# Moving the second LayerNorm out of the attention windows and into the groups that read its rows back

## The chip, the cores and the metric

The kernel runs on one core of a Trainium2 chip. The metric is device microseconds of one execution, the median of the runs shown. A core has five engines with a queue of their own each, taken in order: TensorE (PE, with its weight loads as PEld), VectorE (DVE), ScalarE (ACT), GpSimd (POOL) and SyncE (SP), which here issues nearly all transfers between the chip's memory and SBUF. Engines wait for each other through semaphores.

## The reference

For 16 batches of 128 rows of 512 numbers (cut to what matters):

```python
x = x + tanh(g_xattn[0]) * xattn(layernorm(x), ctx, ctx, gamma)   # 8 heads, softmax over 512 positions
x = x + tanh(g_ffn[0]) * ffn(layernorm(x), ...)                   # the second LayerNorm: mean and variance over the 512
# ffn: h = u @ down_w + down_b; logits = u @ router_w + router_b - cost; top 2 of 8 experts, softmax of the two;
#      out = sum of gate * expert(h) + 0.1 * shared(h); out @ up_w + up_b + gelu(u) @ core_w + core_b
def _layernorm(x, axis=-1, eps=1e-05):
    m = jnp.mean(x, axis=axis, keepdims=True)
    v = jnp.var(x, axis=axis, keepdims=True)
    return (x - m) / jnp.sqrt(v + eps)
```

## The kernel before

It is one program in two parts that overlap at their seam. **Attention** goes by windows `w` = -1 to 17, one batch to a window, and each batch is in work for several windows: in window `w` PE computes the scores of batch `w` (`nat`, 16 blocks) and, seven steps of eight behind, its transposed scores (`st`, into the three banks of `ring`) and the products with the values (`pv`). DVE takes 16 maxima a window (`mx`, line 716), ACT the exponentials (line 641). Windows 4 to 13 are a hardware loop; the others are unrolled. A batch `b` has its denominators' reciprocal (`recip`) in window `b+2`: the sums `U` go to memory, come back as `dc`, `recip` makes `rc`, which goes to memory and comes back spread out as `rd`. POOL then makes `att` and `x1` (the batch's new rows, in `ao`). In window `b+3` comes the second LayerNorm of these rows: DVE does `xstats` and `xaggr` (placed behind the 7th and 8th maximum, `PLACED`), POOL does `xnegm`, `xveps`, `xrstd`, `u` (the normalised rows, in `un`) and `x1t` (the rows plus a bias); SP stores `un` to `u_rows` and `ao` to `x_rows`.

**The second part** (`ffn`) works on four groups `r` of four batches. For a group SP loads its four normalised tiles as one 1 MB transfer into `ub[r]` (tile `XA`, or `u` for `r` = 2; `load_u`), PE transposes them (`uT`, four blocks of 128 columns `i` with four transposes each), then come the router's logits (`lg`, `lt`), the down projection (`h`), the routing on DVE (`lred` to `su`; `G` is the gates' table, which PE's transpose `gt` needs), the shared expert (`a`, `y`), the core product (`core`), and on POOL the scattering of rows (`sc`). After the four groups come 43 blocks of expert work and the output.

The seam is written by hand: `places` puts pieces of group 0 on PE behind given `pv` steps of batch 15, in windows 16 and 17; DVE's `set_up` (the copies `uf` of the transposed rows, then memsets and constant terms, then `lpc`) stands ahead of `recip` of batch 14, `select_0` and `low_0` stand ahead of later jobs; POOL has the casts `uhp` there. `late` holds what is left of batch 15's rows. The names that the change touches are these functions, `dve_small`, `pool_jobs`, `last_x1`, `last_u` and `last_norm`.

## Time and profile before

| | |
|---|---|
| median of 3 runs | 713.09 us (712.41 to 714.76) |
| the profiled execution | 715.21 us, of which the profile's span is 713.4 us |
| busy share of the span | PE 93%, ACT 74%, DVE 72%, POOL 65% |
| attention windows | about 11 to 348 us of the span |
| seam and the four groups | about 348 to 472 us |
| expert blocks and output | about 472 to 713 us |

The span is cut by the profiler's first and last instruction; 1.8 us of the execution lie around it. Busy shares are means over these three stages, which have different limits: in attention PE, ACT and DVE are all busy more than nine tenths of a window, in the expert blocks PE alone is.

### The profile page before, as it was taken

The numbers are of one execution on the slowest core, as the hardware profiler recorded it, in microseconds if no ns is written. First come the engines' busy times: TensorE is split into PE (matmuls) and PEld (weight loads), VectorE is DVE, ScalarE is ACT, GpSimd is POOL, SyncE is SP. The second block draws the span as 40 slices with busy tenths as digits, with TensorE's granted clock in tenths as the row PEclk, the third lists the DMA queues.
The fourth block names the chain that finished last, engine by engine and source line by source line (L and its number), as shares of the span: only waits on it lengthen the run. The fifth ranks groups of instructions, "written<-read, shape, count | busy, mean of one in ns | idle before, by whom it ended". The sixth has DMA issues, their size and how long they took to land.

```text
span 713.4 us, 20683 instructions
## 1 busy us (share of the span) xinstructions
PE 663.6 (93%) x6005; PEld 353.1 (49%) x6005; DVE 512.6 (72%) x859; ACT 530.9 (74%) x1125; POOL 465.6 (65%) x464
## 2 busy tenths in 40 slices
PE   1799999999999999999999898879999999999998
PEld 0122223223333333322345554458989999998744
DVE  4989999989999999999769666564344444344456
ACT  2389998989899999999888467348777677777411
POOL 3557798887898888886947622404666665675722
PEclk9999999999999999999999999989999999999999
DMA  6655575665666566555335652548988888686587
GB/s 203 210 161 171 183 250 181 193 205 189 202 202 208 171 217 203 184 189 178 113 117 168 232 173 93 176 116 145 177 113 139 120 125 124 97 117 96 59 285 255
DMA packets 128176, 120.15 MB, mean 168 GB/s; under 512 B 64100, under 2 KB 97636, under 8 KB 128104
## 3 DMA queue, kind: packets, MB, share of 16 engines
q1 hardware_dynamic: 114680, 104.09, 50.4%
q0 software_dynamic: 12192, 14.16, 12.6%
q10 hardware_dynamic: 1232, 0.98, 0.4%
q8 instruction: 40, 0.66, 0.4%
q14 instruction: 32, 0.26, 0.1%
HBM read 60.25 MB, written 49.10 MB: 153 GB/s over the span
## 4 chain that ended last, share of the span: by engine, by line
PE 72%; DVE 9%; issue 6%; DMA 5%; SPq 3%; ACT 3%; POOL 1%; DVEq 0%; ACTq 0%
PE EH L1331 24%; PE Y L1331 15%; PE pv L570 13%; PE ring L557 9%; DVE mx L716 6%; PE nat L545 5%; ACT P L641 2%; DMA k_scratch<-khl 1%; SPq L404 1%; DVE statx L697 1%; POOL y_sums L2229 1%; PE ring L589 1%; DMA q_scratch<-qhl 1%; PE ring L580 1%; DMA den_scratch<-U 1%
## 5 line engine op out<-in xcount | busy, mean ns | idle before, releaser
L716 DVE TENSOR_REDUCE mx<-nat 128x2 f32<-128x1024 f32 x256 | 296.7, 1212 | 23.4 <-PE nat L545 22.5
L641 ACT ACTIVATE P<-ring 128x512 f32<-128x512 f32 x512 | 279.4, 603 | 20.2 <-PE ring L557 10.4
L2229 POOL DMA_INDIRECT y_sums<-ysb,to x74 | 124.2, 1679 | 92.0 <-DVE ysb L2163 74.5
L570 PE MATMUL pv<-P,VT 128*32 128x256 f32 x2048 | 158.9, 394 | 0.4
L545 PE MATMUL nat<-KS,QS 48*128 48x512 f16 x512 | 112.2, 398 | 24.1 <-DMA QS<-q_scratch 13.4
L557 PE MATMUL ring<-QS,KS 49*128 49x512 f16 x512 | 124.3, 392 | 8.3 <-ACT P L641 8.2
L1331 PE MATMUL EH<-XA,whi 128*128 128x256 f16 (+1 forms) x688 | 104.6, 258 | 0.0
L1331 PE MATMUL Y<-whi,u 128*128 x592 | 104.0, 273 | 0.1
L570 PEld LDWEIGHTS pv<-P,VT 128*32 128x32 f32 x2048 | 44.1, 109 | 92.1 <-issue 45.1
L2113 DVE TENSOR_TENSOR u<-X,u 128x512 f16<-128x512 f32 x62 | 42.7, 689 | 64.9 <-ACT u L1737 64.0
L557 PEld LDWEIGHTS ring<-QS,KS 49*128 49x128 f16 x512 | 32.5, 93 | 112.1 <-ACT P L641 95.1
L1331 PE MATMUL EH<-XA,wlo 128*128 128x256 f16 (+1 forms) x344 | 84.5, 258 | 0.0
L1331 PE MATMUL Y<-wlo,u 128*128 x296 | 80.7, 273 | 0.0
L1731 ACT ACTIVATE X<-EH,bcur 128x256 f32<-128x256 f32 x124 | 63.2, 559 | 16.1 <-PE EH L1331 10.4
L1331 PEld LDWEIGHTS EH<-XA,whi 128*128 x688 | 64.0, 98 | 6.0
L1331 PEld LDWEIGHTS Y<-whi,u 128*128 128x128 f16 x592 | 57.9, 98 | 7.1 <-issue 0.3
L545 PEld LDWEIGHTS nat<-KS,QS 48*128 48x128 f16 x512 | 26.1, 95 | 37.8 <-DVE mx L716 22.4
L1737 ACT CAST u<-X 128x512 f16<-128x512 f32 x62 | 38.3, 618 | 5.2
L1331 PEld LDWEIGHTS EH<-XA,wlo 128*128 x344 | 33.6, 98 | 2.9
L1331 PEld LDWEIGHTS Y<-wlo,u 128*128 128x128 f16 x296 | 28.9, 98 | 3.2
L1745 ACT CAST uh<-Y 128x256 f16<-128x256 f32 x16 | 6.0, 372 | 31.4 <-PE Y L1580 31.4
L2163 DVE TENSOR_TENSOR ysb<-Y,gcur 128x512 f32<-128x512 f32 x29 | 19.9, 688 | 12.8 <-PE Y L1331 8.8
(282 smaller groups left out, 1035.5 us busy)
## 6 DMA issues: line engine op xcount, KB each, us to landing
XA<-in_wall SPq DMA_DIRECT2D x8, 800.0 KB, 4.4
u<-in_wall SPq DMA_DIRECT2D x8, 800.0 KB, 4.4
...
```

The costliest lines, as they stand in the source:

```text
L404: sp.dma_start(dst[HALF * a:HALF * a + K_QK, g, :, :], src).then_inc(t_stk[g][b % 2].sem, 16)
L545: m = pe.matmul(nat[k % 2][:, a, :], QS[i][r, g, n, q0:q0 + P], KS[i][r, g, n, :], start=True, stop=True)
L557: pe.matmul(ring[place[key] % 3][:, :], KS[i][r, g, n, lb * P:lb * P + P], QS[i][r, g, n, :], start=True, stop=True).then_inc(t_ring.sem, 1)
L570: m = pe.matmul(pv[32 * j:32 * j + 32, q], VT[i][:, lb, g, j, :], Pb[4 * (s % 2) + j][:, q], start=(lb == 0 and half == 0), stop=(lb == 3) ...
L641: act.activation(Pb[4 * (s % 2) + j][:, :], bank[:, :], ACT.Exp).then_inc(t_use.sem, 1)
L716: dve.tensor_reduce(mx[:, k // 8, :, k % 8], nat[k % 2][:, :, :], AX.X, ALU.max).then_inc(t_max.sem, 1)
L1331: m = pe.matmul(dst, l, r, start=first and n == 0, stop=last and n == 2, skip_group_check=skip)
L1731: m = act.activation(af[j % 2][:, tile, :], EH[j % 2][:, n, s * BLK:(s + 1) * BLK], ACT.Gelu, bias=bcur[:, j % 2, tile:tile + 1], scale=bc ...
L1737: act.copy(ah[j % 2][:, 2 * n:2 * n + 2, :], af[j % 2][:, 2 * n:2 * n + 2, :]).then_inc(t_ah.sem, 1)
L2113: dve.tensor_tensor(al[j % 2][:, 2 * n:2 * n + 2, :], af[j % 2][:, 2 * n:2 * n + 2, :], ah[j % 2][:, 2 * n:2 * n + 2, :], ALU.subtract).th ...
L2163: dve.tensor_tensor(ysb[j % 2][:, :, :], EY[j % 2], gcur[:, j % 4, :].unsqueeze(2).broadcast_to([P, 2, LAT]), ALU.mult).then_inc(t_dve.sem, 1)
L2229: pool.indirect_dma_start(out=ysum[:, :], out_offset=bass.IndirectOffsetOnAxis(ap=to[:, j % 2, a:a + 1], axis=0), in_=ysb[j % 2][:, a, :], ...
```

## The change

Attention stores `ao` itself (the raw rows after `x1`) to `u_rows`, and a tile `xb` with the bias added to `x_rows`. `xstats`, `xaggr`, `xnegm`, `xveps`, `xrstd` and `u` are gone from the windows. For each group two new functions do the normalisation after its load: `row_stats(r)` on DVE (four `bn_stats`, four `bn_aggr`) and `normed(r)` on POOL (three operations on 128x4 numbers, then four on 128x512, in place). PE's `uT` now waits for `normed`'s four tiles and no longer for the load alone; group 0's transposes stand two `pv` steps later. `select_0` is merged into `low_0`, and all four `uhp` stand together.

```diff
@@ dve_small, pool_jobs
-               ([(w - 3, "xstats"), (w - 3, "xaggr")] if w >= 3 else []) + \
-            jobs += [(w - 3, n) for n in ("xnegm", "xveps", "xrstd", "u", "x1t")]
+            jobs.append((w - 3, "x1t"))
@@ attention, sync
-                ck.wait(t_pool, s, "u")
-                sp.dma_start(us[ck.index(s)], un[:, :]).then_inc(t_us.sem, 16)
+                ck.wait(t_pool, s, "x1")
+                sp.dma_start(us[ck.index(s)], ao[s % 2][:, :]).then_inc(t_us.sem, 16)
                 ck.wait(t_pool, s, "x1t")
-                sp.dma_start(x1s[ck.index(s)], ao[s % 2][:, :]).then_inc(t_st.sem, 16)
+                sp.dma_start(x1s[ck.index(s)], xb[:, :]).then_inc(t_st.sem, 16)
@@ attention, vector
-        PLACED = {1: ("stats",), 2: ("aggr",), 5: ("recip",), 6: ("xstats",), 7: ("xaggr",)}
+        PLACED = {1: ("stats",), 2: ("aggr",), 5: ("recip",)}
...
@@ attention, gpsimd
             elif what == "x1t":
-                ck.wait(t_pool, b, "u")
-                done(pool.tensor_tensor(ao[i][:, :], ao[i][:, :], keep["tb"][:, :], ALU.add))
+                ck.wait(t_pool, b, "x1")
+                ck.wait(t_st, b - 1)
+                done(pool.tensor_tensor(xb[:, :], ao[i][:, :], keep["tb"][:, :], ALU.add))
...
@@ ffn, tensor
             if name == "uT":
-                if i == 0:
-                    wait(pe, t_uu[r % 2], r)
                 for t in range(G4):
+                    if i == 0:
+                        wait(pe, t_nu, r, t)
                     m = pe.transpose(dst[:, t * P:t * P + P], ub[r][:, t, i * P:i * P + P], ident)
...
-        places = {(B - 1, "pv", 0): lambda: rows_0(0, 2), (B - 1, "pv", 1): lambda: rows_0(2, LB), (B - 1, "pv", 3): logits_0,
+        places = {(B - 1, "pv", 2): lambda: rows_0(0, 2), (B - 1, "pv", 3): lambda: rows_0(2, LB), (B - 1, "pv", 4): logits_0,
@@ ffn, vector
+        def row_stats(r):
+            wait(dve, t_uu[r % 2], r)
+            if r == 0:
+                dve.wait_ge(t_zp.sem, 1)
+            for t in range(G4):
+                wait(dve, t_mv, r - 1, t)
+                dve.bn_stats(sx[:, t, :], ub[r][:, t, :]).then_inc(t_sx.sem, 1)
+            for t in range(G4):
+                wait(dve, t_sx, r, t)
+                if t == 0:
+                    wait(dve, t_ln, r - 1, "veps")
+                dve.bn_aggr(mv[:, t, :], sx[:, t, :]).then_inc(t_mv.sem, 1)
...
         def set_up():
+            row_stats(0)
             ends["early"](dve)
...
-        def select_0():
+        def low_0():
             for o in ops_0[LB + 1:upto((0, "r", "dz"))]:
                 do(*o)
-
-        def low_0():
+            row_stats(1)
             dve.wait_ge(t_in2.sem, t_in2.value)
...
-                    if o == (1, "r", "ms"):
-                        ends["late"]["vector"]()
+                    if o == (1, "gl", 1):
+                        row_stats(2)
+                    elif o == (1, "core", 0):
+                        row_stats(3)
...
@@ ffn, gpsimd
+        def normed(r):
+            wait(pool, t_mv, r, G4 - 1)
...
+            pool.tensor_scalar(ln[:, :, 0], mv[:, :, 0], -1.0, None, ALU.mult).then_inc(t_ln.sem, 1)
+            pool.tensor_scalar(ln[:, :, 1], mv[:, :, 1], EPS, None, ALU.add).then_inc(t_ln.sem, 1)
...
+            pool.tensor_tensor(ln[:, :, 2], ln[:, :, 1], cst[:, K_PH:K_PH + 1].broadcast_to([P, G4]), ALU.pow).then_inc(t_ln.sem, 1)
...
+            for t in range(G4):
+                pool.tensor_scalar(ub[r][:, t, :], ub[r][:, t, :], ln[:, t, 0:1], ln[:, t, 2:3], ALU.add, ALU.mult).then_inc(t_nu.sem, 1)
...
             last_rows, last_norm = ends["late"]["gpsimd"]
+            normed(1)
...
                         last_norm()
+                        normed(2)
+                    elif o == (2, "sc", 0):
+                        normed(3)
...
-        return {(1, "whi"): output_bias, (B - 3, "xnegm"): some(("uhp", 0), ("uhp", 1)),
-                (B - 2, "att"): some(("uhp", 2), ("uhp", 3))}, rest
+        return {(1, "whi"): output_bias, (B - 3, "x1t"): lambda: normed(0), (B - 2, "att"): some("uhp")}, rest
```

The order of instructions shows what this does at the seam. First DVE, from the last maxima (`mx`) of attention on; `statx` and `mvx` are `xstats` and `xaggr` of batch 13, `uf` the copies of group 0's transposed rows, `lp<-Y` is `lpc`, `rc<-dc` the reciprocal of batch 14. Before:

```order
L716 TENSOR_REDUCE mx<-nat 128x2 x8
L697 BN_STATS statx<-ao 128x6
L701 BN_AGGR mvx<-statx 128x2
L1998 COPY uf<-Y 128x512 x4
L2061 MEMSET u 128x640
```

And in the change:

```order
L709 TENSOR_REDUCE mx<-nat 128x2 x10
L2044 BN_STATS lp<-XA 128x6 x4
L2049 BN_AGGR mv<-lp 128x2 x4
L1983 COPY uf<-Y 128x512 x4
L2060 MEMSET u 128x640
```

One pair for batch 13 has become four pairs for group 0, still ahead of the copies `uf`; the memsets, the constant terms and `recip` of batch 14 stand behind `uf` as they did.

On POOL at the same place, `tn<-U` to `tn<-tn,ao` are batch 14's sums, `ao<-tn,rd` its `att`, and `uh<-uf` the casts `uhp`. Before:

```order
L745 TENSOR_TENSOR tn<-tn,ao 128x512
L2169 TENSOR_SCALAR uh<-uf 128x512 x2
L756 TENSOR_SCALAR lnx<-mvx 128x1
L758 TENSOR_SCALAR lnx<-mvx 128x1
L761 TENSOR_TENSOR lnx<-lnx,cst 128x1
L765 TENSOR_SCALAR un<-ao,lnx 128x512
L768 TENSOR_TENSOR ao<-ao,tb 128x512
L2169 TENSOR_SCALAR uh<-uf 128x512 x2
L749 TENSOR_TENSOR ao<-tn,rd 128x512
```

And in the change, up to the same `att` and on to `normed(1)`:

```order
L733 TENSOR_TENSOR tn<-tn,ao 128x512
L2204 TENSOR_SCALAR ln<-mv 128x4
L2205 TENSOR_SCALAR ln<-mv 128x4
L2207 TENSOR_TENSOR ln<-ln,cst 128x4
L2210 TENSOR_SCALAR XA<-XA,ln 128x512 x4
L745 TENSOR_TENSOR xb<-ao,tb 128x512
L2169 TENSOR_SCALAR uh<-uf 128x512 x4
L737 TENSOR_TENSOR ao<-tn,rd 128x512
...
L745 TENSOR_TENSOR xb<-ao,tb 128x512
L2204 TENSOR_SCALAR ln<-mv 128x4
L2205 TENSOR_SCALAR ln<-mv 128x4
L2207 TENSOR_TENSOR ln<-ln,cst 128x4
```

One scaled tile for batch 13 has become four for group 0, behind batch 14's sums; `normed(1)` stands behind `x1t` of batch 14.

On PE, from the first `pv` step of batch 15 (`pv<-P,VT` x8); `Y<-cst,XA` is `uT`, `Y<-uf,rws` is `lg`. Before:

```order
L570 MATMUL pv<-P,VT 32x256 x8
L1375 MATMUL Y<-cst,XA 128x128 x8
L580 MATMUL ring<-cst,mx 16x128
L557 MATMUL ring<-QS,KS 128x512 x2
L570 MATMUL pv<-P,VT 32x256 x4
L557 MATMUL ring<-QS,KS 128x512 x2
L570 MATMUL pv<-P,VT 32x256 x4
L1375 MATMUL Y<-cst,XA 128x128 x8
```

And in the change, from the second half of step 2 on:

```order
L570 MATMUL pv<-P,VT 32x256 x4
L1359 MATMUL Y<-cst,XA 128x128 x8
L557 MATMUL ring<-QS,KS 128x512 x2
L570 MATMUL pv<-P,VT 32x256 x4
L557 MATMUL ring<-QS,KS 128x512 x2
L570 MATMUL pv<-P,VT 32x256 x4
L1359 MATMUL Y<-cst,XA 128x128 x8
L557 MATMUL ring<-QS,KS 128x512 x4
L570 MATMUL pv<-P,VT 32x256 x8
L1363 MATMUL Y<-uf,rws 32x512 x4
```

The two pairs of `uT` stand behind steps 2 and 3 and no longer behind steps 0 and 1; `lg`, which stood a whole step apart from them, now follows one step behind the second pair.

## Rows read from the trace of the kernel before

**Rows 1.** Windows: us, busy of PE, PEld, DVE, ACT, POOL; clock, DMA, GB/s.

```profile
209.57:230.29 20.72, 19.96 (x202) 6.47 (x198) 19.85 (x22) 19.33 (x42) 18.17 (x22) 1.00 0.62 200
```

**Rows 2.** Windows of the tile statx alone (DVE busy), the same stretch.

```profile
209.57:230.29 20.72, 0.85 (x2) 1.00 0.62 200
```

**Rows 3.** Timeline of DVE: 5th and 6th maximum of windows 2, 3, 4, 9, 13 to 15.

```profile
60.78 2.36 DVE L716 TENSOR_REDUCE mx<-nat 128x2 f32<-128x1024 f32 x2 [0.75 <-PE nat L545]
...
81.11 2.36 DVE L716 TENSOR_REDUCE mx<-nat 128x2 f32<-128x1024 f32 x2 [0.76 <-PE nat L545]
...
101.70 2.36 DVE L716 TENSOR_REDUCE mx<-nat 128x2 f32<-128x1024 f32 x2 [0.75 <-PE nat L545]
...
209.52 2.36 DVE L716 TENSOR_REDUCE mx<-nat 128x2 f32<-128x1024 f32 x2 [0.75 <-PE nat L545]
...
292.36 2.36 DVE L716 TENSOR_REDUCE mx<-nat 128x2 f32<-128x1024 f32 x2 [0.76 <-PE nat L545]
...
312.99 2.36 DVE L716 TENSOR_REDUCE mx<-nat 128x2 f32<-128x1024 f32 x2 [0.75 <-PE nat L545]
...
333.50 2.36 DVE L716 TENSOR_REDUCE mx<-nat 128x2 f32<-128x1024 f32 x2 [0.82 <-PE nat L545]
```

**Rows 4.** Timeline of PE, where `statx` and `mvx` lie in window 9.

```profile
214.51 0.39 PE L557 MATMUL ring<-QS,KS 49*128 49x512 f16 x1 [0.33 <-ACT P L641]
```

**Rows 5.** Timeline of POOL: start and end of one batch's normalisation in window 9.

```profile
215.18 0.22 POOL L756 TENSOR_SCALAR lnx<-mvx 128x1 f32<-128x1 f32 x1 [0.36 <-DVE mvx L701]
...
216.59 0.76 POOL L765 TENSOR_SCALAR un<-ao,lnx 128x512 f32<-128x512 f32 x1 [0.18 <-POOL lnx L761]
```

**Rows 6.** Timeline of DVE, seam and group 1.

```profile
338.91 9.11 DVE L716 TENSOR_REDUCE mx<-nat 128x2 f32<-128x1024 f32 x8
...
353.53 1.29 DVE L1998 COPY uf<-Y 128x512 f32<-128x512 f32 x2 [1.27 <-PE Y L1375]
...
360.24 0.34 DVE L705 RECIPROCAL rc<-dc 128x32 f32<-128x32 f32 x1
...
374.73 0.26 DVE L1873 TENSOR_TENSOR Gp<-pk 128x96 f32<-128x96 f32 x1
...
375.50 0.35 DVE L705 RECIPROCAL rc<-dc 128x32 f32<-128x32 f32 x1
...
396.12 1.29 DVE L1873 TENSOR_TENSOR Gp<-pk 128x96 f32<-128x96 f32 x1
```

**Rows 7.** Timeline of POOL, seam and group 1.

```profile
351.48 1.27 POOL L745 TENSOR_TENSOR tn<-tn,ao 128x512 f32<-128x512 f32 x1
...
373.63 0.70 POOL L756 TENSOR_SCALAR lnx<-mvx 128x1 f32<-128x1 f32 x1
...
376.37 1.30 POOL L768 TENSOR_TENSOR ao<-ao,tb 128x512 f32<-128x512 f32 x1
...
396.03 1.26 POOL L768 TENSOR_TENSOR ao<-ao,tb 128x512 f32<-128x512 f32 x1
```

**Rows 8.** Timeline of PE: `uT` of group 0 (two pairs) and of group 1.

```profile
349.74 1.09 PE L1375 MATMUL Y<-cst,XA 128*128 128x128 f32 x8
...
352.84 1.09 PE L1375 MATMUL Y<-cst,XA 128*128 128x128 f32 x8
...
377.98 1.92 PE L1375 MATMUL EH<-cst,XA 128*128 128x128 f32 x16
```

**Rows 9.** Timeline of SP's queue: the issue of group 1's load.

```profile
365.59 0.39 SPq L1179 DMA_DIRECT2D XA<-u_rows  x1
```

**Rows 10.** DMA issues, whole span: count, size, median us to landing.

```profile
XB<-x_rows SPq DMA_DIRECT2D x2, 1024.0 KB, 7.2
```

**Rows 11.** The chain that ended last, in group 1: start, us, what.

```profile
397.99 0.44 PE EH L1429 x4
```

**Rows 12.** Windows around two idle stretches of PE; columns as in Rows 1.

```profile
376.00:382.00 6.00, 4.45 (x42) 3.79 (x39) 5.71 (x16) 5.78 (x13) 4.00 (x4) 1.00 0.45 118
...
472.40:474.00 1.60, 1.45 (x8) 1.05 (x9) 1.60 (x4) 0.00 (x0) 0.00 (x0) 0.50 0.12 19
```

More of the change, by code:

```diff
@@ L265, in attention @@
     ao = [A(f"ao{i}", [P, L]) for i in range(2)]
-    xr, statx, mvx, lnx = A("xr", [P, L]), A("statx", [P, 6]), A("mvx", [P, 2]), A("lnx", [P, 4])
-    un = A("un", [P, L])
+    xr = A("xr", [P, L])
+    xb = A("xb", [P, L])
     nat = [ps(f"nat{i}", [P, 2, L], c) for i in range(2)]
@@ L514, in last_x1 @@
             sp.wait_ge(t_pool.sem, t_pool.at[B - 1, "x1t"])
-            sp.dma_start(x1s[B - 1], ao[(B - 1) % 2][:, :]).then_inc(t_st.sem, 16)
+            sp.dma_start(x1s[B - 1], xb[:, :]).then_inc(t_st.sem, 16)
         def last_u():
-            sp.wait_ge(t_pool.sem, t_pool.at[B - 1, "u"])
-            sp.dma_start(us[B - 1], un[:, :]).then_inc(t_us.sem, 16)
+            sp.wait_ge(t_pool.sem, t_pool.at[B - 1, "x1"])
+            sp.dma_start(us[B - 1], ao[(B - 1) % 2][:, :]).then_inc(t_us.sem, 16)
         late["sync"] = last_x1, last_u
@@ L694, in small @@
                 dve.bn_aggr(mv[i][:, :], stats[:, :]).then_inc(t_dve.sem, 1)
-            elif what == "xstats":
-                ck.wait(t_pool, b, "x1")
-                dve.bn_stats(statx[:, :], ao[i][:, :]).then_inc(t_dve.sem, 1)
-            elif what == "xaggr":
-                ck.wait(t_dve, b, "xstats", apart=True)
-                ck.wait(t_pool, b - 1, "xveps", apart=True)
-                dve.bn_aggr(mvx[:, :], statx[:, :]).then_inc(t_dve.sem, 1)
             else:
@@ L721, in body @@
                 small(ck, *job)
-        def last_stats():
-            for what in ("xstats", "xaggr"):
-                small(Clock(dve, 2, t_cst), B - 1, what)
-        late["vector"] = last_stats
         over_windows(dve, body, tail)
@@ L740, in job @@
             elif what == "nb":
-                ck.wait(t_st, b - 2)
+                ck.wait(t_us, b - 2)
                 done(pool.tensor_scalar(ao[i][:, :], U[1][:, :], cme[:, 1:2], 1.0, ALU.mult, ALU.mult))
@@ L753, in job @@
                 done(pool.tensor_tensor(ao[i][:, :], ao[i][:, :], xr[:, :], ALU.add))
-            elif what == "xnegm":
-                ck.wait(t_dve, b, "xaggr")
-                done(pool.tensor_scalar(lnx[:, 0:1], mvx[:, 0:1], -1.0, None, ALU.mult))
-            elif what == "xveps":
-                done(pool.tensor_scalar(lnx[:, 1:2], mvx[:, 1:2], EPS, None, ALU.add))
-            elif what == "xrstd":
-                ck.wait(t_pool, b, "xveps")
-                done(pool.tensor_tensor(lnx[:, 2:3], lnx[:, 1:2], cst[:, K_PH:K_PH + 1], ALU.pow))
-            elif what == "u":
-                ck.wait(t_pool, b, "xrstd")
-                ck.wait(t_us, b - 1)
-                done(pool.tensor_scalar(un[:, :], ao[i][:, :], lnx[:, 0:1], lnx[:, 2:3], ALU.add, ALU.mult))
             elif what == "x1t":
-                ck.wait(t_pool, b, "u")
-                done(pool.tensor_tensor(ao[i][:, :], ao[i][:, :], keep["tb"][:, :], ALU.add))
+                ck.wait(t_pool, b, "x1")
+                ck.wait(t_st, b - 1)
+                done(pool.tensor_tensor(xb[:, :], ao[i][:, :], keep["tb"][:, :], ALU.add))
             elif what == "negm":
@@ L830, in last_norm @@
         def last_norm():
-            for what in ("xnegm", "xveps", "xrstd", "u", "x1t"):
-                job(Clock(pool, 2, t_cst), B - 1, what)
+            job(Clock(pool, 2, t_cst), B - 1, "x1t")
         def last_rows():
@@ L911, in ffn @@
     uf = A("uf", [P, LB, L])
+    mv, ln = keep["mv"], keep["ln"]
+    sx = keep["lp"][:, 0:6 * G4].rearrange("p (t c) -> p t c", t=G4)
     gbs = u[:, :, :].rearrange("p t q -> p (t q)").bitcast(F16)
@@ L996, in ffn @@
     scattered = lambda r, i: t_sf[i - 2] if r == 0 and i >= 2 else t_sc[i]
+    t_sx, t_mv, t_ln, t_nu = T("f_row_stats"), T("f_row_mean"), T("f_row_scale"), T("f_normed")
     t_zr = T("zero_rows", 16)
@@ L1067, in ffn @@
     for r in range(NG):
+        for t in range(G4):
+            for t_ in (t_sx, t_mv, t_nu):
+                t_.plan(r, t)
+        for what in ("negm", "veps", "rstd"):
+            t_ln.plan(r, what)
         t_xx[r % 2].plan(r)
@@ L1608, in do @@
                 wait(act, t_pe, r - 1, "lt", 0)
+                wait(act, t_mv, r, G4 - 1)
                 m = act.copy(lp[:, :], src)
@@ L2164, in collect @@
                               ALU.mult).then_inc(t_dve.sem, 1)
-        return {(B - 2, "recip"): set_up, (B - 2, "xstats"): select_0, (B - 1, "recip"): low_0}, rest
+        return {(B - 2, "recip"): set_up, (B - 1, "recip"): low_0}, rest
     def gpsimd(pool):
@@ L2198, in some @@
             return run
+        def normed(r):
+            wait(pool, t_mv, r, G4 - 1)
+            if r:
+                wait(pool, t_nu, r - 1, G4 - 1)
+            pool.tensor_scalar(ln[:, :, 0], mv[:, :, 0], -1.0, None, ALU.mult).then_inc(t_ln.sem, 1)
+            pool.tensor_scalar(ln[:, :, 1], mv[:, :, 1], EPS, None, ALU.add).then_inc(t_ln.sem, 1)
+            wait(pool, t_ln, r, "veps")
+            pool.tensor_tensor(ln[:, :, 2], ln[:, :, 1], cst[:, K_PH:K_PH + 1].broadcast_to([P, G4]), ALU.pow).then_inc(t_ln.sem, 1)
+            wait(pool, t_ln, r, "rstd")
+            for t in range(G4):
+                pool.tensor_scalar(ub[r][:, t, :], ub[r][:, t, :], ln[:, t, 0:1], ln[:, t, 2:3], ALU.add, ALU.mult).then_inc(t_nu.sem, 1)
         def output_bias():
```

1 line of the change is left out of this document (added).

## The prediction

> **What bounds the kernel now.** I read the table of windows first, for one steady attention window [rows 1]. In 20.72 us PE is busy 19.96, DVE 19.85, ACT 19.33 and POOL 18.17. Three engines share the bound, so taking work from one of them helps only until the next one holds the window. The timelines of DVE, POOL and PE at the seam came next, since order decides there, then SP's issues, the DMA groups and the chain. The change takes work out of thirteen windows and puts it, in larger pieces, on the path from the last maxima to the groups.
>
> **Removed: statistics and scaling in windows 3 to 15.** On DVE `xstats` and `xaggr` go, together 0.85 us a window [rows 2].
>
> What does 0.85 us of DVE buy? The kernel itself tells: window 2 has no second LayerNorm yet, window 3 has. By the same maximum in each [rows 3], window 2 takes 81.11 - 60.78 = 20.33, window 3 101.70 - 81.11 = 20.59: 0.26 apart. At the other end, from 312.99 to 333.50 (20.51) the pair that window 15 would place is missing, and the window before it takes 312.99 - 292.36 = 20.63: 0.12 apart. So the next bound stands right behind, and the trace names it: in the same part of a window PE's `ring` product waits 0.33 us for ACT [rows 4]. I take 0.25 x 13 = **-3.3 us**, from the plainer of the two pairs. The lower end is 0.12 x 13 = -1.6. The upper end is a window at PE's own busy time: 12 windows from 81.11 to 333.50 take 252.39 us, less 12 x 19.96 = 12.9, and with the 13th at what the last of them (20.51) has over PE's time, 0.55, **-13.4**.
>
> On POOL the three small operations (216.59 - 215.18 = 1.41) and `u` (0.76) go, 2.2 us a window [rows 5]. POOL is the least busy of the four [rows 1], so its part counts nothing in the windows.
>
> **Added at the seam, group 0.** A group's statistics are four such pairs, 4 x 0.85 = 3.4 us of DVE [rows 2]. A group's scaling on POOL is 1.41 us for the three small ones and 4 x 0.76 = 3.04, some 4.5 us [rows 5]; 128x4 is taken to cost what 128x1 does, since no row shows it. At most it would be four times 1.41, 4.2 us more for each group on the path; I take the lower end because operations on 128 lanes here cost mostly their start (`lnx` takes 0.22 for one element, `un` 0.76 for 512).
>
> DVE's last eight maxima end at 338.91 + 9.11 = 348.02 [rows 6], so group 0's statistics end near 351.4. POOL's sums for batch 14 ended at 351.48 + 1.27 = 352.75 [rows 7]; with 2.2 us less in front they come sooner, by about one, so scaling starts near 351.7 and ends at 356.2. PE's second `uT` pair can follow one `pv` step behind the first: before, the two pairs stood 352.84 - 349.74 - 1.09 = 2.0 us apart [rows 8]. PE arrives at its first pair two steps later than before, near 354.3, waits about 2 us, ends it near 356.8, ends the second near 359.9, and the last copy `uf` on DVE ends at 360.7. Before, the last pair of copies ended at 353.53 + 1.29 = 354.82 [rows 6]: **+5.9 us**.
>
> Who stands behind these copies? DVE takes its queue in order: memsets, constant terms and `lpc` fill 354.82 to 360.24, and then comes `recip` of batch 14 [rows 6]. None of them needs `uf`, but they stand behind it. So `recip` moves from 360.24 to 366.1.
>
> **Group 1, behind that `recip`.** Its result goes to memory and back, POOL makes `att`, `x1` and then `x1t` of batch 14, and this chain feeds group 1's load. `x1t` ended at 376.37 + 1.30 = 377.67; what stood ahead of it from 373.63 to 376.37 (2.74 us, the small ones and `u`) is gone [rows 7]. So it ends near 377.67 + 5.9 - 2.74 = 380.8. SP issued the load of group 1 at 365.59 [rows 9], in order behind transfers that wait for the same `recip`, so 371.5 now; a 1 MB load lands in 7.2 us at the median [rows 10], at 378.7, and I allow 6 to 7.2. `row_stats(1)` then ends at 381 to 382, `normed(1)`, free to begin when `x1t` and the statistics are done, hands its first tile over near 383 and its last near 385.4. PE's first block of `uT` needs all four; its first quarter ended at 377.98 + 0.48 = 378.5 [rows 8] and now ends near 385.5. Everything on PE stands behind: **+7.0 us**. Were the load hidden and POOL free 1 us earlier, +6; with a load that lands late, +8.
>
> **Group 1, `row_stats(2)`.** It stands ahead of the gates' table `G`, 3.4 us against the 0.85 of batch 15 that leave: 2.55 more. `G` ended at 396.12 + 1.29 = 397.41 [rows 6], and PE's transpose of it began at 397.99 [rows 11], which leaves 0.58, so up to +1.97. Some comes back: the 128x96 operation took 1.29 us beside POOL's `x1t` of 396.03 and 0.26 at 374.73 [rows 6, 7], and `x1t` will lie elsewhere. I take **+1.5** (1 to 2).
>
> **Groups 2 and 3.** `row_stats(3)`, `normed(2)` and `normed(3)` have their loads early and stand beside PE's long products; I give them **+0.3** (0 to 1). The changed stores cost nothing: same bytes, and the raw rows leave earlier, under the attention windows. The merged `select_0` and `uhp` lie in the +5.9 and +7.0 already.
>
> At this one place a page speaks against the change. Row: the same `Gp` operation takes 1.29 us beside a POOL operation and 0.26 without one [rows 6, 7]. The Trainium skill, "SBUF — State Buffer", in "SBUF: two separate sides", says that DVE and GpSimd share one pair of ports, as a lock held for a whole instruction, and that a DVE operation with two SBUF inputs takes part in it against a GpSimd operation that reads SBUF. The trace agrees as far as these two rows go; by the rule the four `u` of a group could hold DVE's routing too, which is rival D's 720.6 in place of the 718.6 below.
>
> **Sum.** 7.0 + 1.5 + 0.3 = 8.8, less 3.3: **+5.5 us**. The profiled execution took 715.21, so 720.7; the median was 713.09, and the same microseconds on it give **718.6**. The expert blocks behind are not touched.
>
> **Rivals.**
> *A, attention gains more than the seam loses.* ACT's wait [rows 4] follows from DVE's maxima, so without the LayerNorm the windows fall to PE's 19.96: -13.4 + 8.8 = -4.6, 708.5. It breaks even at 8.8 / 13 = 0.68 us a window. Against it are the 0.26 and 0.12 of [rows 3]. For it: window 2 and the last windows are unrolled and at the edges, and the loop's (292.36 - 209.52) / 4 = 20.71 may be held by more.
> *B, the seam hides it.* Only PE's stall at the first `uT`, 2.0 us, is paid, because PE has other work until group 1's rows come: 2.0 + 1.5 - 3.3 = +0.2, 713.3. Against it: DVE's order puts `recip` behind the copies, and group 1's first transposes come with 1.55 us of PE's 6.00 idle already [rows 12], no slack to speak of.
> *C, the clock falls.* PE idles some 4 us ahead of `uT` of group 1. Before, an idle of 1.55 us there left the granted clock at 1.00 (2.4 GHz), while the stretch from 472.40, behind an idle of some 4 us, has 0.50 (1.2 GHz) [rows 12]. A half clock over some 3 us more of PE's work gives +3: 721.6.
> *D, POOL holds DVE.* `normed(2)`'s four tiles (3.04 us) hold the routing's small operations on DVE as `x1t` held `Gp`, twice 1.03 us: +2, 720.6.
>
> **How the numbers follow.** Forecast 0.56, with its own range 715.8 to 722.5 (windows -4.3, which is the whole 0.33 of [rows 4] thirteen times, to -1.6; group 1 +6 to +8; `row_stats(2)` +1 to +2; groups 2 and 3 0 to 1). A 0.13, B 0.13, C 0.10, D 0.08. 0.3% is 2.1 us, about what a measurement of this kernel can tell from no change. Slower holds forecast, C and D, 0.74; B is the same, 0.13; A faster, 0.13. The range takes in B and leaves out A, and at the top sums of C or D with dear small operations: 712.5 to 723.
>
> **What the profile after would show.** Attention windows near 20.4 us, with PE's wait for ACT in them; PE's first `uT` of group 0 waiting about 2 us for POOL's scaled tiles; `recip` of batch 14 some 18 us behind the end of the last maxima instead of 360.24 - 348.02 = 12.2; PE idle for several us ahead of `uT` of group 1, released by POOL; `gt` waiting for `G`. The prediction is wrong if windows shorten by over 0.68 us, if the 128x4 operations cost far more than those on 128x1, if PE meets no wait at group 1, or if the expert blocks change their time.

## The result, and the profile after

| | before | changed |
|---|---|---|
| median of 36 runs each | 714.75 us | 717.72 us |
| ratio of the times | | 1.0037, interval 1.0020 to 1.0055 |
| the profiled execution | 715.21 us | 714.04 us |
| the changed kernel again, on the chip of the first four experiments | 715.12 us | 721.11 us, ratio 1.0056 (1.0029 to 1.0083) |

The changed kernel is slower, by some 3 us (717.72 - 714.75 = 2.97; 5.5 was forecast). The ratios leave out executions more than 1.5% above the fastest of the same kernel. Its profiled execution is faster than the one of before all the same. Executions of one kernel differ, and the mean granted clock goes with it: of the changed kernel's, the five at 0.995 took 711.79 to 717.29 us and the ten at 0.988 took 715.60 to 722.03; the profiled one had 0.993, its median execution 0.990. The profiled execution of before had two stretches at 0.50 that are none of the change's doing, at 150 to 154 inside attention and at 472 to 478 behind the groups; the one after had its own at 464 to 468, beside the one at the seam that is read below. So the profile after is read piece by piece, each piece from the end of the last maximum, and no single span stands for the result.

The timeline of DVE after, the rows that answer to [rows 6] (start, us, what, in brackets the idle time before it and who ended it):

```profile
337.50 6.88 DVE L709 TENSOR_REDUCE mx<-nat 128x2 f32<-128x1024 f32 x6 [0.39 <-PE nat L545]
344.29 2.46 DVE L2044 BATCH_NORM_STATS2 lp<-XA 128x6 f32<-128x512 f32 x4
346.67 0.36 DVE L2049 BATCH_NORM_AGGREGATE mv<-lp 128x2 f32<-128x6 f32 x4
354.57 1.45 DVE L1983 COPY uf<-Y 128x512 f32<-128x512 f32 x2 [7.54 <-PE Y L1359]
359.34 1.29 DVE L1983 COPY uf<-Y 128x512 f32<-128x512 f32 x2 [3.32 <-PE Y L1359]
...
364.69 0.34 DVE L698 RECIPROCAL rc<-dc 128x32 f32<-128x32 f32 x1
...
375.16 2.47 DVE L2044 BATCH_NORM_STATS2 lp<-XA 128x6 f32<-128x512 f32 x4 [2.90 <-DMA XA<-u_rows]
...
402.12 0.26 DVE L1858 TENSOR_TENSOR Gp<-pk 128x96 f32<-128x96 f32 x1
```

Last maximum to the end of the last `uf`: 359.34 + 1.29 - 344.38 = 16.25 us, against 6.80 before. `recip` of batch 14 stands 20.31 us behind the last maximum, against 12.22. The operation on `Gp` takes 0.26 us, not the 1.29 of [rows 6].

POOL after: `att` of batch 13, then the rows that answer to [rows 7], and the scaling of group 2:

```profile
343.72 1.27 POOL L737 TENSOR_TENSOR ao<-tn,rd 128x512 f32<-128x512 f32 x1 [10.21 <-DMA rd<-den_scratch]
...
347.84 1.27 POOL L733 TENSOR_TENSOR tn<-tn,ao 128x512 f32<-128x512 f32 x1
349.08 0.23 POOL L2204 TENSOR_SCALAR ln<-mv 128x4 f32<-128x4 f32 x1
...
350.88 3.02 POOL L2210 TENSOR_SCALAR XA<-XA,ln 128x512 f32<-128x512 f32 x4
...
402.31 3.55 POOL L2210 TENSOR_SCALAR u<-u,ln 128x512 f32<-128x512 f32 x4
```

The sums end at 347.84 + 1.27 = 349.11, 4.73 us behind the last maximum. Before, it was 352.75 - 348.02 = 4.73 too [rows 6, 7]: taking the LayerNorm off POOL did not bring them forward. Three operations on 128x4 take 1.80 us, from 349.08 to 350.88.

PE after at group 0's first `uT` pair, and then at group 1 (a wait for `gl`, and the first block of group 1's `uT`), to compare with [rows 8]:

```profile
351.79 0.30 PE L1359 MATMUL Y<-cst,XA 128*128 128x128 f32 x1 [1.28 <-POOL XA L2210]
352.46 0.47 PE L1359 MATMUL Y<-cst,XA 128*128 128x128 f32 x1 [0.36 <-POOL XA L2210]
353.21 0.48 PE L1359 MATMUL Y<-cst,XA 128*128 128x128 f32 x1 [0.28 <-POOL XA L2210]
353.96 1.33 PE L1359 MATMUL Y<-cst,XA 128*128 128x128 f32 x5 [0.27 <-POOL XA L2210]
```

```profile
380.01 0.27 PE L1396 MATMUL Y<-id,gh 128*128 128x128 f16 x2 [2.34 <-DVE gl L1996]
...
383.41 1.64 PE L1359 MATMUL EH<-cst,XA 128*128 128x128 f32 x13 [0.42 <-POOL XA L2210]
```

Windows after at the same two places (us, busy of PE, PEld, DVE, ACT, POOL; granted clock, DMA share, GB/s):

```profile
350.00:352.00 2.00, 0.72 (x9) 0.17 (x6) 0.00 (x0) 1.06 (x2) 1.89 (x3) 1.00 0.00 0
352.00:354.00 2.00, 1.08 (x4) 0.41 (x3) 0.00 (x0) 0.00 (x0) 2.00 (x4) 0.55 0.00 0
354.00:356.00 2.00, 2.00 (x11) 1.19 (x15) 1.37 (x2) 0.14 (x1) 1.71 (x2) 0.50 0.00 0
...
358.00:360.00 2.00, 2.00 (x15) 1.28 (x11) 0.66 (x2) 0.50 (x2) 0.00 (x0) 0.74 0.00 0
...
380.00:382.00 2.00, 1.99 (x20) 1.82 (x21) 1.90 (x11) 1.44 (x3) 1.89 (x4) 1.00 0.07 12
382.00:384.00 2.00, 1.56 (x16) 1.13 (x14) 1.87 (x5) 1.99 (x5) 1.73 (x3) 1.00 0.36 96
```

PE waits 1.28 + 0.36 + 0.28 + 0.27 = 2.19 us for POOL's four tiles. In the middle of these waits, at 352.2, its granted clock falls to 0.50, which is 1.2 GHz, and stays there until 359.0. At group 1 the one wait for `gl` is 2.34 us, and the clock stays at 1.00. `uT` of group 1 ends at 383.41 + 1.64 = 385.05, 40.67 us behind the last maximum; before it was 377.98 + 1.92 - 348.02 = 31.88.

### The profile page after: what moved, and what is told of

The parts are those of the page before. It is cut to its first block, busy times and chain, and to the rows that moved or that the text cites. A ratio compares the mean times of both kernels' runs of the same rounds, so it can differ in the third digit from the quotient of the medians.

```text
span 712.2 us, 20532 instructions
## 1 busy us (share of the span) xinstructions
PE 664.4 (93%) x6005; PEld 353.0 (50%) x6005; DVE 511.0 (72%) x859; ACT 531.7 (75%) x1125; POOL 458.1 (64%) x428
## 4 chain that ended last, share of the span: by engine, by line
PE 64%; DMA 12%; DVE 7%; SPq 5%; issue 4%; POOL 4%; ACT 3%; ACTq 0%; POOLq 0%; DVEq 0%
PE EH L1315 22%; PE Y L1315 13%; PE pv L570 12%; PE ring L557 8%; PE nat L545 4%; DMA k_scratch<-khl 3%; DVE mx L709 2%; DMA rd<-den_scratch 2%; ACT P L641 2%; DMA den_scratch<-rc 2%; SPq L404 2%; DMA q_scratch<-qhl 1%; POOL y_sums L2245 1%; DMA XA<-u_rows 1%; PE ring L589 1%
## 5 line engine op out<-in xcount | busy, mean ns | idle before, releaser
L545 PE MATMUL nat<-KS,QS 48*128 48x512 f16 x512 | 114.2, 395 | 23.7 <-DMA QS<-q_scratch 15.9
L737 POOL TENSOR_TENSOR ao<-tn,rd 128x512 f32<-128x512 f32 x16 | 20.4, 1274 | 46.2 <-DMA rd<-den_scratch 46.2
```

What stands on the lines that cost most here:

```text
L545: m = pe.matmul(nat[k % 2][:, a, :], QS[i][r, g, n, q0:q0 + P], KS[i][r, g, n, :], start=True, stop=True)
L737: done(pool.tensor_tensor(ao[i][:, :], tn[:, :], rd[:, :], ALU.mult))
```

## The experiments

All ratios are to the kernel before, run in the same five rounds on the same chip, with their 95% interval. The first four rows come from one chip, the next four from a second and the last four from a third, where the kernel before took 715.12, 715.20 and 715.72 us; a ratio of one chip beside that of another is the looser comparison. "To uT(1)" is the time from the end of the last maximum to the end of group 1's `uT` in the profiled execution.

| kernel | median us | ratio | to uT(1) |
|---|---|---|---|
| changed, again | 721.11 | 1.0056 (1.0029 to 1.0083) | 41.9 |
| PE kept busy in group 0's wait | 716.61 | 1.0008 (0.9987 to 1.0028) | 38.6 |
| `normed(0)` earlier | 714.63 | 0.9993 (0.9970 to 1.0016) | 36.8 |
| `recip` earlier | 717.57 | 1.0031 (1.0012 to 1.0050) | 37.9 |
| no normalisation of the groups | 715.30 | 1.0008 (0.9990 to 1.0025) | 34.0 |
| DVE's pair back in the windows | 721.88 | 1.0094 (1.0060 to 1.0127) | 39.6 |
| new order at the seam | 713.14 | 0.9970 (0.9949 to 0.9992) | 33.4 |
| before, DVE's order alone | 715.07 | 1.0008 (0.9992 to 1.0024) | 32.1 |
| before, a wait for each tile | 715.50 | 1.0016 (0.9994 to 1.0037) | 32.0 |
| changed, one wait at groups 2 and 3 | 718.14 | 1.0044 (1.0017 to 1.0070) | 41.6 |
| no normalisation, a wait for each tile | 716.67 | 1.0023 (1.0005 to 1.0040) | 34.1 |
| POOL's operations back in the windows | 717.31 | 1.0010 (0.9985 to 1.0036) | 40.7 |

### The changed kernel again

> The changed kernel unaltered, as the control on the chip of the other three, and for a second profiled execution. The first profiled execution took 714.04 us at a mean granted clock of 0.993, below the median of 717.72 at 0.988 to 0.990. Theory: the executions differ by where PE's waits at the seam and in group 1 (1.28, 0.36, 0.28, 0.27 us at group 0's first transposes; 2.34 us at group 1) let the granted clock fall to 0.50; then an execution with a lower mean clock shows a further stretch at 0.50 near 380, and each 0.01 of mean clock costs some 7 us. Rival: the spread comes from other stretches (transfers, expert blocks); then windows at the seam and in group 1 have the same clock as in the first one. Ratio to before 1.002 to 1.0055 either way.

The second profiled execution took 722.10 us at 0.985. PE's wait for `gl` and the windows around it:

```profile
381.18 0.27 PE L1396 MATMUL Y<-id,gh 128*128 128x128 f16 x2 [2.27 <-DVE gl L1996]
```

```profile
380.00:382.00 2.00, 0.82 (x9) 0.85 (x10) 1.97 (x11) 0.40 (x1) 1.80 (x3) 0.87 0.00 0
382.00:384.00 2.00, 2.00 (x7) 1.49 (x7) 1.70 (x7) 0.89 (x3) 2.00 (x4) 0.50 0.07 12
384.00:386.00 2.00, 2.00 (x20) 1.93 (x19) 0.71 (x2) 1.51 (x4) 1.73 (x2) 0.77 0.82 211
```

The wait is 2.27 us, no longer than the 2.34 of the first execution, and this time the clock falls behind it. PE's transposes and products of that place take twice as long until 385. The theory's stretch is there. It is not the only one: this execution also has stretches at 0.50 near 109, inside attention, and near 470 and 481. So the spread comes from several places, and those at the seam are two of them.

### PE kept busy through the wait

```diff
             if lo == 0:
                 ends["scores"](pe)
+                for n in range(28):
+                    pe.transpose(bank(0, "uT", 0)[:, 0:P], ident, ident)
```

> The changed kernel with 28 idle transposes of the identity on PE (about 3.4 us at full clock) ahead of group 0's first uT, into the bank that uT then overwrites: PE arrives at 350.5 as before but works until about 353.9, when POOL's fourth tile is done. Nothing of the wait is removed, only PE is busy in it. Theory that the clock's fall after the wait (0.50 from 352.2 to 359.0) costs time: the last copy uf comes about 2 us earlier after the last maximum (14.3 in place of 16.3), the windows at the seam have clock 1.00, and the kernel is 2 us (0.3%) faster than the changed one. Rival, that only the wait for POOL counts: uf at 16.3 us or later, and time unchanged. Second rival, that the later groups take up whatever is won here: uf earlier, but time within 0.5 us.

PE and its windows here:

```profile
353.30 3.28 PE L1515 MATMUL Y<-cst 128*128 128x128 f32 x28
356.41 1.23 PE L1359 MATMUL Y<-cst,XA 128*128 128x128 f32 x8
```

```profile
354.00:356.00 2.00, 2.00 (x21) 2.00 (x20) 0.00 (x0) 0.00 (x0) 2.00 (x3) 1.00 0.00 0
356.00:358.00 2.00, 2.00 (x20) 1.40 (x22) 0.66 (x2) 0.01 (x1) 2.00 (x3) 1.00 0.00 0
358.00:360.00 2.00, 2.00 (x22) 0.86 (x22) 0.63 (x2) 2.00 (x4) 1.27 (x3) 1.00 0.03 8
```

No wait, clock 1.00 throughout, and the last `uf` ends 14.29 us behind the last maximum in place of 16.25: 2.0 us, as the theory said, although POOL is no faster (its fourth tile is done 9.6 us behind the last maximum, 9.5 in the changed kernel). The ratio falls from 1.0037 (1.0056 on this chip) to 1.0008. In the mean clock it shows too: 0.993 for the median execution, the value of the kernel before, against 0.988 for the changed kernel on the same chip. The clock's fall at group 0's wait costs about 2 us at least.

### Group 0's normalisation earlier on POOL

```diff
-        return {(1, "whi"): output_bias, (B - 3, "x1t"): lambda: normed(0), (B - 2, "att"): some("uhp")}, rest
+        return {(1, "whi"): output_bias, (B - 2, "na"): lambda: normed(0), (B - 2, "att"): some("uhp")}, rest
```

> The changed kernel with POOL's normalisation of group 0 ahead of batch 14's sums (three operations, 349.08 - 346.39 = 2.7 us) in place of behind them. Theory that group 0's wait stands on POOL's order: the statistics are ready 2.65 us after the last maximum, scaling starts there and not at 4.7, the fourth tile is done at about 7.5 in place of 9.5 us after the last maximum, PE waits under 1.4 us in all for it in place of 2.2, its clock stays 1.00, and the last uf comes 3 to 4 us earlier (12.5 to 13.3 us after the last maximum). Time: 2 to 3 us faster than the changed kernel if PE's delay is carried to the end; within 0.5 us if the later groups take it up.

POOL and then PE at the seam:

```profile
346.53 0.23 POOL L2204 TENSOR_SCALAR ln<-mv 128x4 f32<-128x4 f32 x1 [0.67 <-DVE mv L2049]
```

```profile
350.65 0.33 PE L1359 MATMUL Y<-cst,XA 128*128 128x128 f32 x1 [0.36 <-POOL XA L2210]
351.41 0.76 PE L1359 MATMUL Y<-cst,XA 128*128 128x128 f32 x5 [0.43 <-POOL XA L2210]
```

Scaling starts with the statistics, PE waits 0.36 + 0.43 us in place of 2.19, the clock stays at 1.00 there, and the last `uf` comes at 12.27 us. One line of order on POOL takes 1.0056 - 0.9993 = 0.6% off the changed kernel (0.4% from 1.0037), 3 us or more. So POOL's order, with the clock's fall that came of it, made up 16.25 - 12.27 = 3.98 us of group 0's lateness; the rest is taken apart below.

### `recip` of batch 14 earlier on DVE

```diff
         def set_up():
             row_stats(0)
...
+
+        def set_up_2():
             for o in ops_0[:LB]:
                 do(*o)
...
         def low_0():
+            set_up_2()
             for o in ops_0[LB + 1:upto((0, "r", "dz"))]:
```

> The changed kernel with recip of batch 14 between group 0's statistics and the copies uf, in place of behind the copies, the constant terms and lpc; DVE is idle there from 347.0 to 354.6. Its operand is loaded some 5 us after the last maximum. Theory that group 1's delay stands on DVE's order: recip comes 5 to 6 us after the last maximum in place of 20.3, group 1's load 9 us sooner (POOL's att then stands behind the casts uhp alone), DVE's wait of 2.9 us for the load and PE's of 2.34 us for gl and 0.7 and 0.4 us behind it vanish, and the kernel is 3 us faster than the changed one. Rival: PE is late from group 0's own wait and clock, group 1 has its rows in time already; then recip moves and the time stays within 0.5 us.

DVE's `recip` of batch 14 and `row_stats(1)`, PE's wait for `gl` and for a tile of group 1, and POOL's sums of batch 15:

```profile
350.24 0.35 DVE L698 RECIPROCAL rc<-dc 128x32 f32<-128x32 f32 x1 [2.05 <-PE ring L557]
...
371.11 2.47 DVE L2044 BATCH_NORM_STATS2 lp<-XA 128x6 f32<-128x512 f32 x4
```

```profile
377.83 0.27 PE L1396 MATMUL Y<-id,gh 128*128 128x128 f16 x2 [0.34 <-DVE gl L1996]
...
381.06 0.33 PE L1359 MATMUL EH<-cst,XA 128*128 128x128 f32 x1 [0.42 <-POOL XA L2213]
```

```profile
371.94 0.69 POOL L727 TENSOR_SCALAR tn<-U,cme 128x512 f32<-128x512 f32 x1 [9.07 <-ACT U L619]
```

`recip` comes 4.7 us behind the last maximum; DVE no longer waits for group 1's load (2.90 us before the same row of the changed kernel), and PE's wait for `gl` shrinks from 2.34 to 0.34. Group 1's `uT` ends 2.75 us sooner, but 2.28 of these are there at the last `uf` already: it comes at 13.97 us in place of 16.25, since the clock stayed at 1.00 behind group 0's wait. From the last `uf` to the end of group 1's `uT` it is 23.95 us in place of 24.42. So the wait for the load hung on `recip`, as the theory has it, and the next thing stands right behind it: POOL has `normed(1)` behind batch 15's sums, and these wait 9.07 us for ACT. The ratio is 1.0031, against 1.0056 for the changed kernel on this chip and 1.0037 at first; the intervals overlap, so the times do not decide between the theory and its rival.

### No normalisation in the groups

The edit takes every operation out of `row_stats` and `normed`; the second part then works on raw rows.

```diff
             if name == "uT":
+                if i == 0:
+                    wait(pe, t_uu[r % 2], r)
                 for t in range(G4):
-                    if i == 0:
-                        wait(pe, t_nu, r, t)
```

> The changed kernel without the normalisation of the groups: row_stats and normed issue nothing, uT waits for the load alone, so the second part works on raw rows. It leaves the gain of the attention windows and the moved order, and takes away all that the change adds at the seam. Theory that the seam's addition is all of the loss: the last copy uf comes 8 to 9 us after the last maximum (6.8 before, plus the two steps that uT stands later, less batch 13's pair), no clock fall at 352 or 380, and the time is 3 to 4 us below the kernel before (ratio 0.995). Rival, that the windows gain nothing: time equal to the kernel before (ratio 1.000) with the last maximum less than 1.5 us earlier.

The last `uf` came at 11.05 us, not 8 to 9, and the time is that of the kernel before. So what the moved order alone costs (`uT` two steps later, `recip` at 15.1 us) eats the windows' gain. That the normalisation itself makes the rest of the loss is not shown by the ratios: the interval of this 1.0008 touches that of 1.0037, and the same kernel with a wait for each tile has 1.0023. PE in `uT` of group 2:

```profile
406.20 1.11 PE L1359 MATMUL EH<-cst,u 128*128 128x128 f32 x4 [2.85 <-DVE X L2019]
```

The fourth block waits 2.85 us for a bank that DVE reads out late. The changed kernel has no such wait; its `uT` of group 2 runs in one piece.

### What each part is worth in the windows

The pair `statx` and `mvx` back in windows 3 to 15, its result unused (short form):

```diff
+               ([(w - 3, "xstats"), (w - 3, "xaggr")] if 3 <= w < B else []) + \
...
-        PLACED = {1: ("stats",), 2: ("aggr",), 5: ("recip",)}
+        PLACED = {1: ("stats",), 2: ("aggr",), 5: ("recip",), 6: ("xstats",), 7: ("xaggr",)}
```

> The changed kernel with DVE's statx and mvx put back in windows 3 to 15 (their result unused), behind the same maxima; x1t waits for them. POOL's four operations stay away. Theory that 0.85 us of DVE buys 0.25 us a window: the stretch from the first to the last maximum is 3.3 us longer than in the changed kernel (330.0 us there, so 333.3; 334.2 in the kernel before), and the time 3 us more, ratio to before 1.007 to 1.010. Rival, that POOL's shorter chain or the clock in attention made the difference: the stretch stays at 330 to 331.5 us and the ratio at 1.003 to 1.006.

POOL's four operations back, on constants, result unused (`u` goes to `xb` and is overwritten):

```diff
+            if w < B:
+                jobs += [(w - 3, n) for n in ("xnegm", "xveps", "xrstd", "u")]
             jobs.append((w - 3, "x1t"))
```

> The changed kernel with POOL's four operations of batches 0 to 12 put back in windows 3 to 15 (on constants, u into xb, result unused); DVE's pair stays away. Theory that POOL's part is worth nothing in the windows: from the first to the last maximum 330.0 to 331 us as in the changed kernel, ratio 1.003 to 1.006. Rival, that POOL's 2.2 us a window counted too: 332 us or more and a ratio above 1.007. With DVE's pair put back alone the ratio was 1.0094.

The sharpest measure is the first LayerNorm's `stats` on DVE, once a window. First the changed kernel (second execution), then with DVE's pair back, each three windows apart:

```profile
182.55 0.68 DVE L691 BATCH_NORM_STATS2 stats<-X 128x6 f32<-128x512 f32 x1
...
244.37 0.68 DVE L691 BATCH_NORM_STATS2 stats<-X 128x6 f32<-128x512 f32 x1
```

```profile
182.81 0.68 DVE L693 BATCH_NORM_STATS2 stats<-X 128x6 f32<-128x512 f32 x1
...
244.94 0.68 DVE L693 BATCH_NORM_STATS2 stats<-X 128x6 f32<-128x512 f32 x1
```

(244.37 - 182.55) / 3 = 20.61 us a window without the pair, (244.94 - 182.81) / 3 = 20.71 with it, as in the kernel before. With POOL's operations back it is 20.61. So POOL's part is worth nothing and DVE's 0.85 us buy 0.10. The times agree in direction: 1.0094 with the pair back (six executions, on another chip than the control) is the slowest of all, by more than 13 x 0.10 us explain; its interval and the control's overlap. With POOL's operations back the ratio is 1.0010, below the 1.003 to 1.006 that was expected and not above the changed kernel's. The stretch from the first to the last maximum, on which the expectation was put, is a poor measure: in the profile of before it holds a window of 22.60 us with the clock at 0.50, and with POOL's operations back there is such a stretch too. Where none lies inside attention, that stretch is 331.18 us with DVE's pair (the kernel before with a wait for each tile) and 329.60 to 330.55 us without it (six kernels, the changed one 330.04).

### Whether waits for each tile explain groups 2 and 3

Three kernels asked why PE's waits in `uT` of groups 2 and 3, which stand in the profile of before (0.46 and 1.96 us), are gone in the changed kernel. First the kernel before, up to PE's wait near 473, and then the changed one:

```profile
405.87 0.66 PE L1375 MATMUL EH<-cst,u 128*128 128x128 f32 x4 [0.46 <-issue]
...
435.63 0.66 PE L1375 MATMUL EH<-cst,XA 128*128 128x128 f32 x4 [1.96 <-issue]
...
472.55 0.37 PE L1331 MATMUL Y<-whi,b2s 128*128 128x256 f16 x1 [3.96 <-DVE sal L2017]
```

```profile
408.60 1.91 PE L1359 MATMUL EH<-cst,u 128*128 128x128 f32 x16
...
473.59 0.27 PE L1315 MATMUL Y<-whi,b2s 128*128 128x256 f16 x1 [2.26 <-ACT guh L1612]
```

One repeats the wait for the load ahead of each tile in the kernel before:

```diff
-                if i == 0:
-                    wait(pe, t_uu[r % 2], r)
                 for t in range(G4):
+                    if i == 0:
+                        wait(pe, t_uu[r % 2], r)
```

> The kernel before, with the wait for a group's load repeated ahead of each of the first block's four transposes, as the change waits for each of POOL's four tiles. The load is in by then; nothing else differs. In the kernel before, PE's fourth uT block of groups 2 and 3 waits 0.46 and 1.96 us, because DVE and ACT see the end of the last core product late, though it was issued ahead of uT; in the changed kernel those waits are gone. Theory that the waits for each tile do this (PE's semaphores are seen earlier where it stops at a wait): uT of groups 2 and 3 run x16 without a wait and the time falls by 2 to 3 us, ratio 0.996. Rival, that PE's lateness in the changed kernel does it: waits of 0.4 to 2 us stay and the ratio is 1.000.

The second waits once in the changed kernel:

```diff
-                    if i == 0:
-                        wait(pe, t_nu, r, t)
+                    if i == 0 and (r < 2 or t == 0):
+                        wait(pe, t_nu, r, t if r < 2 else G4 - 1)
```

> The changed kernel, where uT of groups 2 and 3 waits once for POOL's fourth tile and not for each tile. Theory that waits for each tile end PE's later wait: uT of groups 2 and 3 break into x12 and x4 with 1 to 3 us between, as in the kernel before and without normalisation, and the time is 2 to 4 us more, ratio to before 1.007 to 1.011. Rival: no such wait comes back, ratio 1.003 to 1.006 as the changed kernel.

The third is the kernel without normalisation with the first one's edit.

> The changed kernel without the normalisation of the groups (second part on raw rows), as before, now with the wait for the load repeated ahead of the first block's four transposes. Without normalisation the ratio was 1.0008 although the last maximum came 4 us earlier: PE then waited 2.85 and 2.07 us in uT of groups 2 and 3, and its clock fell behind each. Theory that the missing waits for each tile took that gain: x16 without a wait, no stretch at 0.50 near 404 to 409 and 436 to 439, ratio 0.992 to 0.996. Rival, that the groups have another floor: ratio 0.999 to 1.002.

`uT` of group 3 in the kernel before with a wait for each tile, and of group 2 in the changed one with one wait:

```profile
431.03 1.47 PE L1375 MATMUL EH<-cst,XA 128*128 128x128 f32 x12
434.57 0.66 PE L1375 MATMUL EH<-cst,XA 128*128 128x128 f32 x4 [2.07 <-DVE XB L2035]
```

```profile
409.87 1.91 PE L1359 MATMUL EH<-cst,u 128*128 128x128 f32 x16
```

The first still breaks into twelve and four with 2.07 us between, the second runs in one piece (its group 3 too, behind 0.58 us for POOL), and the third has 2.07 and 2.02 us. No ratio moves as the theory said. It falls. The waits go with the normalisation being there or not, by what link stays open.

### A new order at the seam

`normed(0)` ahead of batch 14's sums, `normed(1)` ahead of batch 15's, and on DVE memsets, constant terms and `recip` of batch 14 ahead of the copies `uf`; nothing is left out.

```diff
         def set_up():
             row_stats(0)
...
-            for o in ops_0[:LB]:
-                do(*o)
             dve.memset(gbh[:, :, :], 0.0).then_inc(t_zd.sem, 1)
...
             constant_terms()
+
+        def set_up_2():
+            for o in ops_0[:LB]:
+                do(*o)
             do(0, "lpc", 0)
...
         def low_0():
+            set_up_2()
...
-            normed(1)
...
-        return {(1, "whi"): output_bias, (B - 3, "x1t"): lambda: normed(0), (B - 2, "att"): some("uhp")}, rest
+        return {(1, "whi"): output_bias, (B - 2, "na"): lambda: normed(0), (B - 1, "na"): lambda: normed(1), (B - 2, "att"): some("uhp")}, rest
```

> The changed kernel with another order at the seam: on POOL normed(0) ahead of batch 14's sums and normed(1) ahead of batch 15's; on DVE the memsets, constant terms and recip of batch 14 between row_stats(0) and the copies uf, and lpc right behind uf. Nothing is left out. Theory that group 0's wait, the clock's fall behind it and DVE's order make up the loss: uf 12.3 us after the last maximum as with normed(0) moved alone, recip of batch 14 near 8 us, no wait of PE on POOL at uT of group 1, no wait over 1 us for gl, no stretch at 0.50 near 350 or 380; time 3 to 5 us below the kernel before (ratio 0.993 to 0.996). Rival, that the later groups take up what is won: ratio 0.998 to 1.001, as with normed(0) moved alone (0.9993).

PE at the first pair of group 0, then group 1:

```profile
351.12 0.33 PE L1359 MATMUL Y<-cst,XA 128*128 128x128 f32 x1 [0.41 <-POOL XA L2213]
351.88 0.77 PE L1359 MATMUL Y<-cst,XA 128*128 128x128 f32 x5 [0.42 <-POOL XA L2213]
```

```profile
375.66 1.92 PE L1359 MATMUL EH<-cst,XA 128*128 128x128 f32 x16
380.00 0.39 PE L1315 MATMUL EH<-gh,whi 128*128 128x512 f16 x1 [2.42 <-ACT uh L1590]
```

Group 1's `uT` runs in one piece and ends 33.37 us behind the last maximum, 7.3 earlier than in the changed kernel; the granted clock is 1.00 from 350 to 390. What is left of the waits is 2.42 us behind it, for ACT's casts. At 0.9970 it beats the kernel before and, by 0.7% to 0.9%, the changed one (measured on other chips). That is between the theory's 0.993 to 0.996 and the rival's 0.998 to 1.001. Group 1's `uT` still ends 1.5 us later than in the kernel before, about what the windows give, so where the 2 us of gain lie was not followed further. The same move on DVE in the kernel before:

```diff
         def select_0():
+            set_up_2()
             for o in ops_0[LB + 1:upto((0, "r", "dz"))]:
```

> The kernel before with the same move on DVE alone: memsets, constant terms and recip of batch 14 ahead of the copies uf. It tells whether a gain of that order belongs to the change. Theory: before, DVE idles only 1.94 us there and PE of group 1 does not wait for the load (uT of group 1 runs x16 without a wait), so the move puts some 3 us ahead of uf and the time is the same or up to 2 us more (ratio 1.000 to 1.003). Rival: recip earlier helps there as well, ratio 0.995 to 0.998.

It moves nothing there. The changed kernel's DVE is idle for 7.54 us ahead of the first `uf`, while POOL scales; the kernel before has no such gap to fill.

## Why the prediction was right, and where its terms were off

The direction, the place and the range held (717.72 in 712.5 to 723.0); the change cost 3 us where 5.5 were forecast. The terms were less good than the sum, whose errors partly cancel. That 718.6 lies within 1 us of 717.72 is luck besides: the median that it was added to, 713.09 of three executions, is 1.66 us below the 714.75 of all.

**The windows, -3.3: mis-sized.** The step that failed is "0.25 x 13, from the plainer of the two pairs". That pair is at the unrolled edge. In the loop a window goes from 20.71 to 20.61, in window 3 from 20.51 to 20.32, so 12 x 0.10 + 0.19 = 1.4 us. The other pair of [rows 3], 0.12, was the right one. That ACT stands right behind DVE fits: in one loop window of the second execution PE waits 0.66 us for ACT, 0.67 before, and DVE 1.25 us for PE, 0.75 before. Rival A has nothing for it, and its -13.4 also took in the window of 22.60 us whose stretch at 0.50 the LayerNorm did not make.

**Group 0, +5.9: 9.45 measured** (16.25 - 6.80). The variants take it apart, by the last `uf` behind the last maximum: 6.80 before, 11.05 with `uT` two steps later and no normalisation, 12.27 with the normalisation at the start of POOL's gap, 14.29 behind batch 14's sums with PE kept busy, 16.25 as changed. So the place costs 4.25, the normalisation 1.22, POOL's order 2.02 and the clock 1.96. The forecast's 12.7 is near the third of these; two steps failed. "They come sooner, by about one" did not happen: POOL's sums end 4.73 us behind the last maximum as before, because the chain in front of them starts with a wait for a transfer (`att` of batch 13 waits 10.21 us for `rd`) and not with POOL's own work. The three operations on 128x4 took 1.80 us besides, not 1.41. And the wait of about 2 us, forecast well at 2.19, was taken for the whole price; the clock that fell in it cost 2.0 more. That is rival C's mechanism, at the other wait than the one named for it. It had been given 0.10, and it happened in both profiled executions of the changed kernel, though not in that of every variant with the same wait: with `recip` moved, waits of 1.02 + 0.36 + 0.42 + 0.42 us left the clock at 1.00.

**Group 1, +7.0: 8.8 measured** (40.67 - 31.88). It is only 1.8 more, though group 0 stood 3.5 later than forecast: from the last `uf` to the end of group 1's `uT` it is 24.42 us, and 25.08 before, so group 1 added nothing of its own where the forecast had 1.1. `recip` behind the copies was right in kind. What was missed is who queues behind `row_stats(1)`: DVE waits 2.90 us there for the load, `gl` stands behind it, and PE's wait is 2.34 us for `gl` and only 0.42 for POOL.

**`row_stats(2)`, +1.5: nothing measured.** From the end of group 1's `uT` to the end of `Gp` it is 402.38 - 385.05 = 17.33 us, and before 397.41 - 379.90 = 17.51. The operation on `Gp` lost its 1.03 us beside POOL, as weighed, the two on `pk` ahead of it 0.45 (0.74 before, 0.29 after), and four pairs in a row take 2.74 us and not 3.4. Rival D came in small only: beside the scaling of group 1 two operations on `pk` take 0.69 us at 381.27, and at 400.84, ahead of group 2's scaling and beside a POOL operation of 0.22 us, 0.32. That agrees with the lock of which the Trainium skill ("SBUF — State Buffer", "SBUF: two separate sides") speaks. But PE did not wait for it, and POOL's four tiles of group 2 took longer too, 3.55 us in place of 3.02.

**Groups 2 and 3, +0.3: they gave back.** From the end of group 1's `uT` to the end of PE's wait near 473 it is 473.59 - 385.05 = 88.54 us, before 472.55 - 379.90 = 92.65: 4.1 less. The waits in the middle of `uT` of groups 2 and 3 in the kernel before are gone, 0.46 + 1.96 us, and those for ACT's casts behind `uT` of groups 1 and 2 went from 1.55 + 1.47 us to 0.71. This is rival B's idea at another place, and its reason was not found. In other profiled executions the stretch is 93.67 and 96.12 us (the two variants of the kernel before) and 89.87 to 92.91 us (the changed kernel again, one wait, POOL's operations back): the direction holds, the size varies. Behind it, to the end of the span, it is 238.61 us and before 240.85, where the kernel before has its stretch at 0.50 (472 to 478) and the changed one none. In sum: -1.4 + 8.8 - 4.1 = +3.3, beside +2.97 of the medians. The pieces come from single executions, so the agreement is no proof; but it shows how a seam 8.8 us later can end only 3 us later.
